# Expert tiles of two 64-row halves, with an expert each, in a fused recurrence and mixture-of-experts kernel on one Trainium2 core

## The chip, the cores and the metric

The kernel runs on one core of a Trainium2 chip (trn2). Its time is the device time of one launch in microseconds; the value compared is the median of several runs. Engines are named as the profile names them: PE is TensorE (PEld its weight loads), DVE VectorE, ACT ScalarE, POOL GpSimd and SP SyncE.

## The reference

Everything is fp32. The input `x` has 4 batches of 1024 tokens of 128 values. The first layer is a gated linear recurrence over tokens with 16 heads of 8 x 8 state; only the last third of a tripled output is used, so that only one token in three gets a sum from it. The second layer is a mixture of 16 experts of which each token takes one, and a shared FFN that all tokens take:

```python
x = x + _L0_attn_ref(_layernorm(x), ...)          # the recurrence
x = x + _L0_ffn_ref(_layernorm(x), ...)

def _L0_ffn_ref(hidden_states, w_router, gate_up_proj, down_proj, w_gate, w_up, w_down):
    logits = x @ w_router.T                         # 16 experts
    _, top_idx = jax.lax.top_k(logits, 1)
    scores = jax.nn.sigmoid(logits) * mask          # mask: one-hot of top_idx
    masked_inputs = scores.T[:, :, None] * x[None, :, :]
    gate_up = jnp.einsum('eth,ehf->etf', masked_inputs, gate_up_proj)   # 128 -> 2 * 256
    gate, up = jnp.split(gate_up, 2, axis=-1)
    expert_out = jnp.einsum('etf,efh->eth', up * silu(gate), down_proj) # 256 -> 128
    shared = silu(x @ w_gate.T) * (x @ w_up.T) @ w_down.T
    return shared + expert_out.sum(axis=0)
```

## The kernel before

**Two sets of tokens.** Tokens that the recurrence adds nothing to (OTHERS, 2728 rows) can pass through the mixture of experts early. The rest (MIXED, 1368 rows) can only do so after it. Rows are scattered with indirect DMAs into a list sorted by expert, in which each expert's part begins at a new tile of 128 rows, so that a tile has one expert. The class `Tokens` (L41) allots tiles for the worst case: `need = (valid - E) // P + E`, rounded up to a pair (`U` = 2): 38 tiles for OTHERS and 26 for MIXED, which makes 19 and 13 pairs. A table `te` of the tiles' experts is worked out on DVE (`tile_bases` L1457, `route` L1511, `route_others_ends` L1498).

**A pair of tiles** goes through all engines. SP loads it from the sorted list (`load` L578, `load_rows` L735), PE transposes it (`x_transposes`, L2241), ACT copies the result out (`copy_x`, L1055). PE multiplies each tile by its expert's gate and up weights (`gate_up`, L2247: 128 rows to 512 columns, `gu` is picked with a register that `next_experts` loads from the table, L2232), ACT takes the silu of one half (`silu`, L1061), DVE multiplies it with the other (`gate`, L1582), PE transposes (`h_transposes`, L2254), ACT copies (`copy_h`, L1065), PE multiplies by the down weights (`down`, L2264), and ACT copies the result out (`copy_y`, L1070), or DVE adds it to the shared FFN's part (`add_base`, L1906). An fp32 matmul is two passes on PE, and a record in the trace is a pass, so that "x2" at L2247 is one tile.

PE's order within a pair is written out by hand:

```python
if ahead:                                   # pairs(run), L2273
    next_experts(run, i, k + 1)
    gate_up(run, i, k + 1, (k + 1) % 2, 0)
h_transposes(run, i, k)
if ahead:
    gate_up(run, i, k + 1, (k + 1) % 2, 1)
if ahead > 1:
    x_transposes(run, i, k + 2, k % 2, loaded(i, k + 2))
down(run, i, k, now if ahead else then)
```

**Three runs of pairs.** `RUNS` puts the 32 pairs in three places.

1. Twelve OTHERS pairs (`BESIDE`) beside *the chain*, in which DVE carries the states of 32 chunks forward in 63 steps, each a multiply (L1796) and a reduce (L1801). POOL puts one more operand in place for each step (L1358), a step ahead of DVE's reduce, which waits for it (`s_cb`); POOL's copy in turn waits for an earlier reduce (`s_ca`). DVE does the gate of pair k after chain step 36 + 3k (`beside`, L1773), and those of the last pairs after the chain.
2. Seven OTHERS pairs in *the second recurrence* of 11 steps after the chain, one a step. A step is products on DVE (L1689), sums over them on PE (`forward`, L2303 to L2308, the last of them with a term that ACT makes, `v_term` L1110), and an update on DVE (L1703 to L1710). A pair begins in one step and ends in the next (`step`, L2310), with its matmuls between the two `forward`s and behind them. Among the steps stand matmuls for the recurrence's output (`output`, L2341) with 32 columns of weights each, four of them side by side in column tiles.
3. All 13 MIXED pairs at *the end*, one behind the other. DVE adds the shared part, POOL scatters the rows to the output (L1410), and SP stores rows of OTHERS in between (`store_others`, L745).

Of the kernel before, what the change touches and what calls it, by code (L numbers as in the profile page):

```python
# [17 lines left out]
C = 32  # L18
P = 128
# [15 lines left out]
U = 2  # L35


class Tokens:
# [34 lines left out]
def constants():  # L73
# [22 lines left out]
    parts["tile_rows"] = np.tile(P * np.arange(OTHERS.tiles)[None, :], (P, 1))  # L96
    parts["tile_row"] = P * p[:, None]
# [124 lines left out]
def build(nc, a, out, xs, ys, scr):  # L222

    ctx = ExitStack()
    with ctx:
# [133 lines left out]
        for t in (MIXED, OTHERS):  # L359
# [22 lines left out]
            if t is MIXED:  # L382
                q["r_te"], q["r_tf"] = take(t.tiles * E), take(t.tiles)
            else:
                q["r_te"], q["r_tf"] = take(E), take(1)
# [15 lines left out]

            q["te"] = sb("te_" + t.name, [1, t.tiles // U * 4], I32)

# [15 lines left out]
        def xT_shared(t, g):  # L419
# [14 lines left out]
                                                           ].rearrange("p (b u d) -> p b u d", b=DEEP, u=U)  # L434
        e_to = sb("e_to", [P, MIXED.tiles // U, U], I32)
# [26 lines left out]
        def b_out_of(b):  # L462
# [22 lines left out]
        s_to, s_sent = sem("s_e_tokens"), two("s_e_sent")  # L485
        s_rv, s_rg = sem("s_route_vector"), sem("s_route_gpsimd")
# [9 lines left out]
        BESIDE = 12  # L496
        RUNS = [Run(OTHERS, 0, BESIDE, 0, (0, 0)),
                Run(OTHERS, BESIDE, both - BESIDE, BESIDE, ((BESIDE + 1) // 2, BESIDE // 2)),
                Run(MIXED, 0, MIXED.tiles // U, both, ((BESIDE + 1) // 2 + both - BESIDE, BESIDE // 2))]
        block = ctx.enter_context(nc.Block())  # L500
# [92 lines left out]
        def _(sp):  # L593
# [162 lines left out]
            stores = [(b, part) for b in range(B) for part in range(5)]  # L756
            for k in range(DEEP):
                load_rows(k)
            for k in range(2, run.n):
# [4 lines left out]
                if k >= 3:  # L764
                    for b, part in stores[2 * k - 6:2 * k - 4]:
# [5 lines left out]
        def _(act):  # L771
# [343 lines left out]
            def step(i, begins, ends, more=True):  # L1115
# [6 lines left out]
                if begins:  # L1122
                    copy_x(run, i, 0, 0)
                if ends:
# [5 lines left out]

            v_term(0, 0)
            step(0, True, False)
# [42 lines left out]
        def _(pool):  # L1175
# [173 lines left out]

            pool.wait_ge(s_xz, 48)  # L1350
            pool.wait_ge(s_idx, 1)
            for m in range(1, 2 * C):
# [6 lines left out]
                if m in SCATTER_AT:  # L1359
                    scatter_tile(OTHERS, SCATTER_AT.index(m))  # L1360
                if m == C + ENDS[1] + 5:
# [53 lines left out]
        def _(dve):  # L1415
# [41 lines left out]
            def tile_bases(q):  # L1457

                en = lambda ap: ap.rearrange("p (e n) -> p e n", e=E)
                link(V.tensor_scalar(q["r_ni"], q["r_sum"], float(P - 1), None, ALU.add))  # L1460
                link(V.tensor_scalar(q["r_ni"], q["r_ni"], 7, 7, ALU.logical_shift_right, ALU.logical_shift_left))
# [4 lines left out]
            def route_part(part):  # L1466
# [27 lines left out]
                if part == 9:  # L1494
                    link(V.tensor_scalar(q["r_te"], q["r_ti"], c["tile_row"], None, ALU.is_le))
                    V.tensor_reduce(q["r_tf"], q["r_te"], AX.X, ALU.add).then_inc(s_rv, 1)

            def route_others_ends():  # L1498
# [8 lines left out]
                V.tensor_scalar(q["te"][:].rearrange("p (m u) -> p m u", u=4)[:, :, 0:U],  # L1507
                                bank[b][0:1, 0:t.tiles].rearrange("p (m u) -> p m u", u=U), float(E - 1), None, ALU.min
                                ).then_inc(s_taken[b], 1)

            def route(t):  # L1511
# [42 lines left out]
                link(V.tensor_tensor(te, q["r_ti"][0:1].unsqueeze(1).to_broadcast([1, t.tiles, E]),  # L1554
                                     c["tile_rows"][0:1, 0:t.tiles].unsqueeze(2).to_broadcast([1, t.tiles, E]), ALU.is_le))
                link(V.tensor_reduce(q["r_tf"][0:1], te, AX.X, ALU.add))
                V.tensor_scalar(q["te"][:].rearrange("p (m u) -> p m u", u=4)[:, :, 0:U],
                                q["r_tf"][0:1].rearrange("p (m u) -> p m u", u=U), float(E - 1), None, ALU.min
# [323 lines left out]
            route(MIXED)  # L1882
            for g in range(1, len(MIXED.groups)):
# [7 lines left out]

            dve.wait_ge(s_gat[0], 16 * AHEAD)
# [543 lines left out]
```

## Time and profile before

| | |
|---|---|
| median of 3 runs | 582.58 us (581.49 to 583.02) |
| span of the profiled execution | 578.3 us |
| PE busy | 513.8 us, 89% of the span |
| DVE busy | 465.3 us, 80% |
| POOL busy | 391.1 us, 68% |
| ACT busy | 275.4 us, 48% |
| pairs beside the chain | about 330 to 376 us of the span |
| second recurrence | about 376 to 472 us |
| MIXED pairs | about 517 to 568 us |

The span is the time from the first to the last instruction of one profiled execution; the measured time has some microseconds around it. The busy share of an engine is a mean over stages which different engines end, so it doesn't say what bounds a stage. That is read from the chain of waits, which follows the work that ended last back in time, and from the spacing of an instruction that comes once in every round of a loop.

### The profile page before, as it was taken

The numbers are of one execution on the slowest core, as the hardware profiler recorded it, in microseconds if no ns is written. First come the engines' busy times: TensorE is split into PE (matmuls) and PEld (weight loads), VectorE is DVE, ScalarE is ACT, GpSimd is POOL, SyncE is SP. The second block draws the span as 40 slices with busy tenths as digits, with TensorE's granted clock in tenths as the row PEclk, the third lists the DMA queues.
The fourth block names the chain that finished last, engine by engine and source line by source line (L and its number), as shares of the span: only waits on it lengthen the run. The fifth ranks groups of instructions, "written<-read, shape, count | busy, mean of one in ns | idle before, by whom it ended". The sixth has DMA issues, their size and how long they took to land.

```text
span 578.3 us, 7106 instructions
## 1 busy us (share of the span) xinstructions
PE 513.8 (89%) x1883; PEld 272.4 (47%) x1883; DVE 465.3 (80%) x782; ACT 275.4 (48%) x579; POOL 391.1 (68%) x401
## 2 busy tenths in 40 slices
PE   3799999999999999889888898989999999789992
PEld 2544434445554534344355555544554346446552
DVE  4889999998999999999788898589999888524331
ACT  3657655455554645333254266554554435614341
POOL 3288788978787878875697433347767767576554
PEclk9999999999999999999899999999999999999997
DMA  6910125930000378000261123311100001143440
GB/s 173 213 48 18 37 66 143 302 97 1 1 0 1 96 237 284 0 1 1 61 168 38 47 57 93 97 36 29 36 28 10 10 1 47 64 151 104 109 115 0
DMA packets 42411, 43.65 MB, mean 75 GB/s; under 512 B 4776, under 2 KB 35622, under 8 KB 41992
## 3 DMA queue, kind: packets, MB, share of 16 engines
q1 hardware_dynamic: 38212, 36.66, 23.6%
q0 software_dynamic: 3120, 6.09, 3.7%
q10 hardware_dynamic: 1040, 0.43, 0.3%
q8 instruction: 17, 0.28, 0.2%
q14 instruction: 22, 0.18, 0.1%
HBM read 24.79 MB, written 19.37 MB: 76 GB/s over the span
## 4 chain that ended last, share of the span: by engine, by line
PE 60%; DVE 18%; issue 8%; POOL 6%; ACT 5%; DMA 2%; POOLq 0%; SPq 0%; DVEq 0%; ACTq 0%
PE ps L2247 9%; DVE grown L1696 6%; PE ps L2196 6%; PE ps L2264 5%; PE ps L2206 5%; PE ps L2197 5%; POOL grown L1293 4%; DVE ps L1730 3%; PE ps L2305 3%; PE ps L1952 3%; PE ps L2308 3%; PE ps L2306 3%; PE ps L2178 2%; PE ps L2254 2%; PE ps L2164 2%
## 5 line engine op out<-in xcount | busy, mean ns | idle before, releaser
L1696 DVE TENSOR_TENSOR grown<-ps,steps 128x1536 f32<-128x1536 f32 x64 | 112.2, 1752 | 1.7
L1293 POOL TENSOR_TENSOR grown<-grown 128x512 f32<-128x512 f32 x64 | 80.6, 1268 | 41.7 <-DVE grown L1718 41.1
L2196 PE MATMUL ps<-grown,cst 128*128 128x512 f32 x128 | 69.4, 624 | 11.9 <-DVE grown L1696 11.5
L2247 PE MATMUL ps<-steps 128*128 x128 | 65.8, 610 | 5.6 <-issue 4.9
L1038 ACT ACTIVATE uv<-ps 128x512 f32<-128x512 f32 x64 | 38.1, 597 | 65.5 <-DVE grown L1718 64.1
L1172 POOL TENSOR_TENSOR uv<-uv,steps 128x512 f32<-128x512 f32 x64 | 67.5, 1075 | 0.0
L2197 PE MATMUL ps<-grown,cst 128*128 128x512 f32 x128 | 66.1, 598 | 0.0
L2206 PE MATMUL ps<-uv,cst 128*128 128x512 f32 x128 | 60.4, 594 | 0.1
L1381 POOL TENSOR_TENSOR early<-state,qT 128x512 f32<-128x512 f32 x22 | 37.7, 1712 | 32.2 <-DVE state L1710 32.2
L1582 DVE TENSOR_TENSOR e_h<-rk,ps 128x256 f32<-128x256 f32 x64 | 25.3, 418 | 36.9 <-PE ps L2254 20.1
L1718 DVE TENSOR_TENSOR grown<-ps,steps 128x512 f32<-128x512 f32 x64 | 43.5, 680 | 5.6 <-PE ps L2196 5.0
L1724 DVE TENSOR_TENSOR ps<-ps,steps 128x512 f32<-128x512 f32 x64 | 44.2, 691 | 1.8 <-PE ps L2197 1.7
L1730 DVE TENSOR_TENSOR ps<-ps,grown 128x512 f32<-128x512 f32 x60 | 41.6, 693 | 4.2 <-POOL grown L1293 3.1
L1061 ACT ACTIVATE rk<-ps 128x256 f32<-128x256 f32 x64 | 23.9, 384 | 39.6 <-PE ps L2247 38.7
L2196 PEld LDWEIGHTS ps<-grown,cst 128*128 128x128 f32 x128 | 21.7, 191 | 43.2 <-DVE grown L1696 30.8
L1410 POOL DMA_INDIRECT out<-e_y,e_to x26 | 25.8, 991 | 21.8 <-DVE e_y L1906 17.5
L2197 PEld LDWEIGHTS ps<-grown,cst 128*128 128x128 f32 x128 | 24.6, 192 | 31.2 <-issue 31.2
L2264 PE MATMUL ps<-steps,e_hT 128*128 x256 | 35.9, 283 | 3.4 <-ACT e_hT L1065 3.4
L2206 PEld LDWEIGHTS ps<-uv,cst 128*128 128x128 f32 x128 | 24.2, 190 | 30.9 <-issue 29.8
L1358 POOL COPY early<-early 128x32 f32<-128x32 f32 x63 | 20.8, 338 | 24.9 <-DVE early L1801 24.5
L2264 PEld LDWEIGHTS ps<-steps,e_hT 128*128 128x128 f32 x256 | 31.5, 191 | 9.9 <-issue 8.9
L1110 ACT ACTIVATE uv<-steps,cst 128x128 f32<-128x128 f32 x88 | 30.6, 511 | 8.4 <-PE ps L2308 8.4
(258 smaller groups left out, 1045.8 us busy)
## 6 DMA issues: line engine op xcount, KB each, us to landing
steps<-gate_up_proj SPq DMA_DIRECT2D x1, 4096.0 KB, 15.6
slot_rows<-no_row SPq DMA_DIRECT2D x1, 3469.5 KB, 15.8
steps<-slot_rows SPq DMA_DIRECT2D x13, 257.0 KB, 3.0
xs_others<-zeros SPq DMA_DIRECT2D x1, 2496.0 KB, 10.9
steps<-xs_others SPq DMA_DIRECT2D x19, 128.0 KB, 2.2
ys_others<-e_y SPq DMA_DIRECT2D x19, 128.0 KB, 1.8
early<-chain_m SPq DMA_DIRECT2D x4, 512.0 KB, 6.3
xf<-x SPq DMA_DIRECT2D x4, 495.0 KB
```

Source lines behind the costliest of these rows:

```text
L1038: S.activation(ucopy[:, h], bank[2 * h + 1], ACT.Copy).then_inc(s_uc[h], 1)
L1172: return G.tensor_tensor(wide(dst, w), wide(src, w), per_col(tile, k, 1, h, w), ALU.mult)
L1293: G.tensor_tensor(decayed[:, h], decayed[:, h], work[:, h, 1], ALU.add).then_inc(s_add[h], 1)
L1696: V.tensor_tensor(grown[:, :, h].rearrange("p e (x w) -> p e x w", w=HD), st, per_col(tile, FF, 3, h, HD), ALU.mult).then_inc(s_prod[h], 1)
L1718: V.tensor_tensor(wide(work[:, h, 1], HD), wide(ps[h][:, 1], HD), per_col(tile_of(i), PP, 1, h, HD), ALU.mult).then_inc(s_uterm[h], 1)
L1724: V.tensor_tensor(wide(bank[2 * h], HD), wide(bank[2 * h], HD), per_col(tile_of(i), K, 1, h, HD), ALU.mult).then_inc(s_term[h], 1)
L1730: V.tensor_tensor(dst, bank[2 * h], decayed[:, h], ALU.add).then_inc(s_state[h], 1)
L2196: T.matmul(bank[2 * h + 1], c["block"], work[:, h, 1], start=True, stop=True).then_inc(s_usum[h], 1)
L2197: T.matmul(bank[2 * h], c["minus"], work[:, h, 0], start=True, stop=True).then_inc(s_red[h], 1)
L2206: T.matmul(bank[4 + h], c["ident"], vterm[:, h], start=i in (0, L1), stop=i + 1 in (L1, NT)).then_inc(s_ba[h], 1)
L2247: T.matmul(b_gu(run, b)[u], e_xT[:, b, u], gu[:, bass.ds(ex * (2 * F), 2 * F)], start=True, stop=True).then_inc(s_eg, 1)
L2264: ins = T.matmul(b_y(run, k % 2)[:, u * D:(u + 1) * D], e_hT[:, u, f * P:(f + 1) * P], dw[:, bass.ds(ex[u] * F + f * D, D)], start=(f == 0 ...
```

## The change

A tile of 128 rows is now two halves of 64 rows (`SUB`), and each half has an expert of its own. An expert's part of the sorted list begins at a new half. 58 halves are needed for OTHERS and 37 for MIXED: 30 and 20 tiles, 15 and 10 pairs, 25 in all. Ten OTHERS pairs lie beside the chain, five in the second recurrence, and ten MIXED pairs at the end.

On PE each gate_up of 128 rows becomes two matmuls of 64 rows to 512 columns, the lower half's to output partitions 0 to 63 and the upper half's to 64 to 127; each of the four matmuls in `down` also becomes two. The lower half's expert weights are picked with a register as before. The upper half's are copied to a buffer at a fixed place ahead of time, 128x512 and 128x256 for each tile, and PE waits for the copies (`s_upper`). The copies are made by POOL beside the chain (in its loop of chain copies, at steps 30 + 3k and 35 + 3k), by ACT in the second recurrence (between `copy_x` and `copy_h`), and by DVE at the end. Each group of copies first loads two registers from the table, which now has four experts per pair. SP stores three pieces of OTHERS rows per MIXED pair, before two.

```diff
 class Tokens:
-        self.need = (valid - E) // P + E
-        self.tiles = -(-self.need // U) * U
+        self.need = (valid - E) // SUB + E
+        self.tiles = -(-self.need // (2 * U)) * U
+        self.subs = 2 * self.tiles
...
-        BESIDE = 12
+        BESIDE = 10
...
+        def upper_copied(run, k, down):
+            first = 2 * run.g0
+            if not down:
+                return first + max(2 * k, 1)
+            return first + min(2 * k + 3, 2 * run.n)
+
+        def upper_experts(engine, run, k, regs):
+            engine.load(regs, fb[run.t.name]["te"][0:1, (k + run.first) * 4 + U:(k + run.first) * 4 + 2 * U])
+            return [engine.snap(r, min_val=0, max_val=E - 1) for r in regs]
...
                 if k >= 3:
-                    for b, part in stores[2 * k - 6:2 * k - 4]:
+                    for b, part in stores[3 * k - 9:3 * k - 6]:
                         store_others(b, part)
...
+            def upper_gate_up(i):
+                g = i + run.g0
+                act.wait_ge(s_eg, (g - 1) * U)
+                for u, ex in enumerate(upper_experts(act, run, i, expert)):
+                    ins = S.activation(w_gu_others[:, i % 2, u], gu[:, bass.ds(ex * (2 * F), 2 * F)], ACT.Copy)
+                ins.then_inc(s_upper, 1)
...
+            def upper_gate_up(k):
...
+                if k >= 2:
+                    pool.wait_ge(s_eg, (k - 1) * U)
+                for u, ex in enumerate(upper_experts(pool, RUNS[0], k, expert)):
+                    ins = G.tensor_copy(w_gu_others[:, k % 2, u], gu[:, bass.ds(ex * (2 * F), 2 * F)])
+                ins.then_inc(s_upper, 1)
+
+            def upper_down(k):
...
+                if k >= 2:
+                    pool.wait_ge(s_ey, k - 1)
+                for u, ex in enumerate(upper_experts(pool, RUNS[0], k, expert)):
+                    ins = G.tensor_copy(w_dw_others[:, k % 2, u], dw[:, bass.ds(ex * F, F)])
+                ins.then_inc(s_upper, 1)
+
+            UPPER_GATE_UP_AT = [30 + 3 * k for k in range(BESIDE)]
+            UPPER_DOWN_AT = [35 + 3 * k for k in range(BESIDE)]
...
             def pair(i, k, ahead):
+                if ahead > 1:
+                    upper_gate_up(k + 2)
                 if ahead:
                     gate(RUNS[2], i, k + 1, (k + 1) % 2)
+                if ahead:
+                    upper_down(k + 1)
                 add_base(i, k)
...
-                T.matmul(b_gu(run, b)[u], e_xT[:, b, u], gu[:, bass.ds(ex * (2 * F), 2 * F)],
+                T.matmul(b_gu(run, b)[u][0:SUB], e_xT[:, b, u, 0:SUB], gu[:, bass.ds(ex * (2 * F), 2 * F)],
+                         start=True, stop=True)
+                if not u:
+                    pe.wait_ge(s_upper, upper_copied(run, i + k, False))
+                T.matmul(b_gu(run, b)[u][SUB:], e_xT[:, b, u, SUB:], upper(run)[0][:, (i + k) % 2, u],
                          start=True, stop=True).then_inc(s_eg, 1)
...
+                pe.wait_ge(s_upper, upper_copied(run, i + k, True))
                 for u in range(U):
+                    y = b_y(run, k % 2)[:, u * D:(u + 1) * D]
                     for f in (0, 1):
-                        ins = T.matmul(b_y(run, k % 2)[:, u * D:(u + 1) * D], e_hT[:, u, f * P:(f + 1) * P],
-                                       dw[:, bass.ds(ex[u] * F + f * D, D)], start=(f == 0), stop=(f == 1))
+                        T.matmul(y[0:SUB], e_hT[:, u, f * P:f * P + SUB], dw[:, bass.ds(ex[u] * F + f * D, D)],
+                                 start=(f == 0), stop=(f == 1))
+                        ins = T.matmul(y[SUB:], e_hT[:, u, f * P + SUB:(f + 1) * P],
+                                       upper(run)[1][:, (i + k) % 2, u, f * D:(f + 1) * D], start=(f == 0), stop=(f == 1))
```

How the instructions stand on two engines, before and after the change, in program order. The names are operation, output and inputs; an ISA row is a wait or a register's work. First PE in one pair beside the chain, before (`steps` holds the expert weights, `ps` is PSUM, `cst` the identity matrix):

```order
L2232 TENSOR_LOAD te_others
L2247 ISA
L2247 MATMUL ps<-steps 128x512
L2254 MATMUL ps<-cst,e_h 128x128 x4
L2247 ISA
L2247 MATMUL ps<-steps 128x512
L2241 MATMUL ps<-cst,steps 128x128 x2
L2259 ISA
L2264 ISA
L2264 MATMUL ps<-steps,e_hT 128x128
```

And the same stretch with the change (`early` and `uv` hold the copies of the upper halves' weights); this is the last pair of the run, which has no transposes of another pair (L2356) ahead of its down:

```order
L2347 TENSOR_LOAD te_others
L2362 ISA
L2362 MATMUL ps<-steps 64x512
L2366 MATMUL ps<-early,steps 64x512
L2373 MATMUL ps<-cst,e_h 128x128 x4
L2362 ISA
L2362 MATMUL ps<-steps 64x512
L2366 MATMUL ps<-early,steps 64x512
L2378 ISA
L2385 ISA
L2385 MATMUL ps<-steps,e_hT 64x128
L2387 MATMUL ps<-uv,e_hT 64x128
```

Each 128-row matmul has become two 64-row matmuls in a row, with transposes of full width between them as before.

POOL beside the chain, before (chain copies L1358, and the DMAs that scatter rows before the chain's second half and take states out in it):

```order
L1358 COPY early<-early 128x32
L1187 DMA xs_others<-state,slots_others 4992x128
L1358 COPY early<-early 128x32 x26
L1337 DMA chain_s<-early 1024x1x64
L1358 COPY early<-early 128x32 x4
```

And with the change (the chain copy is now L1442):

```order
L1442 COPY early<-early 128x32 x2
L528 TENSOR_LOAD te_others
L529 ISA
L1428 COPY uv<-steps 128x256
L1428 ISA
L1428 COPY uv<-steps 128x256
L1442 COPY early<-early 128x32
L528 TENSOR_LOAD te_others
L529 ISA
L1418 COPY early<-steps 128x512
L1418 ISA
L1418 COPY early<-steps 128x512
```

In every three chain copies POOL now has two groups, each of a register load and two weight copies, which stood nowhere in the kernel before.

## Rows read from the trace of the kernel before

**Rows 1.** the chain of waits beside the chain: start us, us, what (one pair)
```profile
337.26 1.12 PE ps L2247 x2
338.38 0.44 PE ps L2254 x4
338.82 0.86 PE ps L2247 x2
339.68 0.22 PE ps L2241 x2
339.90 0.97 PE ps L2264 x8
340.87 0.17 issue
```

**Rows 2.** VectorE's timeline beside the chain, the gates: start us, us, engine, line, operation, out<-in
```profile
333.83 0.74 DVE L1582 TENSOR_TENSOR e_h<-rk,ps 128x256 f32<-128x256 f32 x2
...
337.35 0.74 DVE L1582 TENSOR_TENSOR e_h<-rk,ps 128x256 f32<-128x256 f32 x2
...
367.73 0.74 DVE L1582 TENSOR_TENSOR e_h<-rk,ps 128x256 f32<-128x256 f32 x2
```

**Rows 3.** the chain of waits, last stage
```profile
523.93 1.12 PE ps L2247 x2
...
562.91 1.12 PE ps L2247 x2
```

**Rows 4.** busy time by window: us, then PE, PEld, DVE, ACT, POOL, PEclk, DMA share, GB/s
```profile
273.80:275.90 2.10, 0.02 (x1) 0.00 (x0) 2.10 (x3) 0.21 (x1) 2.10 (x3) 1.00 0.00 0
277.00:281.00 4.00, 4.00 (x7) 1.34 (x6) 3.35 (x6) 0.60 (x1) 2.37 (x3) 0.57 0.00 0
517.00:568.00 51.00, 46.32 (x227) 29.28 (x228) 17.18 (x39) 21.52 (x52) 28.92 (x41) 1.00 0.42 109
```

**Rows 5.** the chain of waits, second recurrence
```profile
426.09 1.13 PE ps L2305 x2
...
434.81 1.12 PE ps L2305 x2
```

**Rows 6.** TensorE's timeline at the recurrence's end, matmuls and then one weight load
```profile
453.04 1.02 PE L2308 MATMUL ps<-uv,cst 128*128 128x512 f32 x2
454.00 3.79 PE L2341 MATMUL ps<-early,cst 128*32 128x512 f32 x16
457.71 1.13 PE L2305 MATMUL ps<-grown,cst 128*128 128x512 f32 x2
...
454.88 0.15 PEld L2341 LDWEIGHTS ps<-early,cst 128*32 128x32 f32 x4 [0.73 <-issue]
```

**Rows 7.** GpSimd's timeline beside the chain
```profile
333.02 0.50 POOL L1358 COPY early<-early 128x32 f32<-128x32 f32 x1 [0.52 <-DVE early L1801]
334.04 0.24 POOL L1358 COPY early<-early 128x32 f32<-128x32 f32 x1 [0.51 <-DVE early L1801]
```

**Rows 8.** GpSimd's timeline at the start
```profile
1.23 3.62 POOL L1178 MEMSET xf<- 128x4224 f32 x1
...
6.95 0.29 POOL L1182 COPY wge<-wgs 128x128 f32<-128x128 f32 x1 [1.80 <-DMA wgs<-Wg]
```

**Rows 9.** the page's costliest groups: operation, xcount | busy us, mean ns | idle before
```profile
L1293 POOL TENSOR_TENSOR grown<-grown 128x512 f32<-128x512 f32 x64 | 80.6, 1268 | 41.7 <-DVE grown L1718 41.1
...
L1718 DVE TENSOR_TENSOR grown<-ps,steps 128x512 f32<-128x512 f32 x64 | 43.5, 680 | 5.6 <-PE ps L2196 5.0
```

**Rows 10.** TensorE's register loads: xcount, ns min/median/max, first to last start, forms
```profile
L2232 PEldq TENSOR_LOAD <-te_others x19: 532/537/970, 329.0 to 432.6; - x19
```

**Rows 11.** ScalarE's timeline in a step of the second recurrence
```profile
420.70 0.60 ACT L1065 ACTIVATE e_hT<-ps 128x512 f32<-128x512 f32 x1 [2.92 <-PE ps L2254]
```

**Rows 12.** all engines' timeline, second recurrence's start
```profile
376.19 3.99 DVE L1689 TENSOR_TENSOR grown<-state,steps 128x1024 f32<-128x1024 f32 x2
...
379.53 1.12 PE L2305 MATMUL ps<-grown,cst 128*128 128x512 f32 x2 [0.47 <-ACT e_y L1070]
```

More of the change, by code:

```diff
@@ L35 @@
 U = 2
+SUB = P // 2
 class Tokens:
@@ L95, in constants @@
     parts["prefer"] = np.tile(E - np.arange(E)[None, :], (P, 1))
-    parts["tile_rows"] = np.tile(P * np.arange(OTHERS.tiles)[None, :], (P, 1))
-    parts["tile_row"] = P * p[:, None]
+    parts["sub_rows"] = np.tile(SUB * np.arange(MIXED.subs)[None, :], (P, 1))
+    parts["sub_row"] = SUB * p[:, None]
     at, n = {}, 0
@@ L382, in build @@
             if t is MIXED:
-                q["r_te"], q["r_tf"] = take(t.tiles * E), take(t.tiles)
+                q["r_te"], q["r_tf"] = take(t.subs * E), take(t.subs)
             else:
@@ L499, in build, with upper @@
                 Run(MIXED, 0, MIXED.tiles // U, both, ((BESIDE + 1) // 2 + both - BESIDE, BESIDE // 2))]
+        def upper(run):
+            return (w_gu_mixed, w_dw_mixed) if run.t is MIXED else (w_gu_others, w_dw_others)
+        def upper_copied(run, k, down):
[6 more added lines that the diff above has]
+            return [engine.snap(r, min_val=0, max_val=E - 1) for r in regs]
         block = ctx.enter_context(nc.Block())
@@ L1123, in step @@
                     copy_x(run, i, 0, 0)
+                    if i + 1 < run.n:
+                        upper_gate_up(i + 1)
+                    upper_down(i)
                 if ends:
@@ L1129, in step, with upper_down @@
                     copy_y(run, i, -1, 0, i * 16 + 16 * run.base[0])
+            expert = [act.alloc_register(f"upper{u}") for u in range(U)]
+            def upper_gate_up(i):
[4 more added lines that the diff above has]
+                ins.then_inc(s_upper, 1)
+            def upper_down(i):
+                g = i + run.g0
+                act.wait_ge(s_ey, g - 1)
+                for u, ex in enumerate(upper_experts(act, run, i, expert)):
+                    ins = S.activation(w_dw_others[:, i % 2, u], dw[:, bass.ds(ex * F, F)], ACT.Copy)
+                ins.then_inc(s_upper, 1)
+            assert BESIDE % 2 == 0
             v_term(0, 0)
+            act.wait_ge(s_upper, 2 * run.g0)
+            upper_gate_up(0)
             step(0, True, False)
@@ L1882, in _, with upper_gate_up, upper_down @@
             route(MIXED)
+            expert = [dve.alloc_register(f"upper{u}") for u in range(U)]
+            dve.wait_ge(s_te, 1)
+            def upper_gate_up(k):
+                if k >= 2:
+                    dve.wait_ge(s_eg, (k - 1 + RUNS[2].g0) * U)
+                for u, ex in enumerate(upper_experts(dve, RUNS[2], k, expert)):
+                    ins = V.tensor_copy(w_gu_mixed[:, k % 2, u], gu[:, bass.ds(ex * (2 * F), 2 * F)])
+                ins.then_inc(s_upper, 1)
+            def upper_down(k):
+                if k >= 2:
+                    dve.wait_ge(s_ey, k - 1 + RUNS[2].g0)
+                for u, ex in enumerate(upper_experts(dve, RUNS[2], k, expert)):
+                    ins = V.tensor_copy(w_dw_mixed[:, k % 2, u], dw[:, bass.ds(ex * F, F)])
+                ins.then_inc(s_upper, 1)
             for g in range(1, len(MIXED.groups)):
```

50 lines of the change are left out of this document (40 added, 10 removed).

## The prediction

> **What bounds the kernel now.** I read the chain of waits first, stretch by stretch, because the change touches three stages that end differently; then the spacing of one repeated instruction in each stage, which gives its period; then single instructions, for prices that the change needs.
>
> Beside the chain (the stretch in which DVE runs the 63-step recurrence and TensorE the first OTHERS pairs) the chain of waits runs almost wholly on PE: one pair is gate_up 1.12, transposes 0.44, gate_up 0.86, transposes 0.22, down 0.97 and 0.17 of issue, 3.78 us [rows 1]. DVE's gates confirm it: nine intervals of three chain steps take 367.73 - 333.83 = 33.90, 3.77 each, while two gates can stand 3.52 apart (333.83 to 337.35), so DVE is close behind PE [rows 2]. In the last stage, the MIXED pairs, the first gate_up comes round 10 pairs later after 562.91 - 523.93 = 38.98, 3.90 a pair, again on PE [rows 3]. There PE works 46.3 of 51.0 us and DVE only 17.2 [rows 4]. In the second recurrence a step takes 434.81 - 426.09 = 8.72, and its forward matmuls are on the chain [rows 5]; the pair fills PE between them. So all three stages pay for what a pair costs PE. A pair saved is worth 3.8 to 3.9 at the end, but next to nothing where a recurrence runs anyway.
>
> **Part by part: the last stage.** 13 MIXED pairs become 10: 3 x 3.90 = -11.7. What does a pair cost now? Each gate_up of 128 rows (two passes of 512 columns) becomes two of 64 rows, four passes in two column tiles; down likewise. Whether the halves overlap is not shown directly. The nearest rows are the 16 narrow passes of L2341 (32 columns of weights each, four tiles): 3.79 in all, their loads after the first in fours 0.90 apart, so four passes cost two wide ones (2 x 0.43, from 0.86 for the gate_up of [rows 1]) [rows 6]. I read this as: two tiles run side by side at full rate, and take a split gate_up as no longer than the whole one. The lower end is no growth; the upper end, a narrow pass that itself takes 0.90, is rival 2.
>
> What is left is the change of tile width. From wide to narrow: the last wide passes would be done at 453.04 + 2 x 0.43 = 453.90, the narrow start at 454.00: 0.10. From narrow to wide: 454.00 + 4 x 0.90 = 457.60, the wide start at 457.71, 0.11 late, and its first two passes take 1.13 where two in full flow take 1.02: another 0.11 [rows 6]. The order above gives narrow gate_up, wide transposes, narrow gate_up, wide transposes, narrow down: two changes each way, 2 x 0.10 + 2 x 0.22 = 0.64. A part may hide in the 0.17 of issue; I take 0.6 a pair. The Trainium skill ("TensorEngine Tiling (Array Packing)", Tiling Modes, Key Properties) says that tiles work independently, loads and matmuls in parallel, but that changing the tiling mode drains TensorE; the rows agree in kind, and by the first half of the rule alone the change would gain its whole 11.7 here. Nine intervals of 0.6 are 5.4 and the first pair adds 0.3: the last stage gives -11.7 + 5.7 = **-6.0**. DVE's copies there (four a pair; a 128x512 DVE instruction takes at most 0.68 [rows 9]) add under 2.8 us a pair to 17.2/13 = 1.3, 4.1 in 4.5: just covered.
>
> **Beside the chain.** Ten pairs, not twelve, but the chain's 63 steps set the length, so no pair is worth anything unless it was the pace-setter. POOL copies the weights in the chain loop, between its chain copies. In three steps POOL then has: three chain copies of 0.24 to 0.50, 1.24 [rows 7]; two copies 128x512 and two 128x256. The trace of before has no such copy on POOL. Its 128x128 copy takes 0.29 and its memset 3.62 for 4224 columns, 0.857 ns a column [rows 8]: 0.62 and 0.40, together 2.04. Memset reads nothing, so this is the low end; the high end is a two-input 128x512 at 1.27 [rows 9], 3.8 together. I take the low one, as the 128x128 copy is the nearest row. Two register loads: 0.54 each as on PE [rows 10], 1.07. One wait of 0.51 on DVE of the three [rows 7]. Sum 4.86 for three steps, above PE's 3.77 + 0.6 = 4.37: **POOL becomes the pace-setter**, and DVE's reduce waits for its chain copy. Nine intervals: 9 x (4.86 - 3.77) = +9.8. The copies ahead of the first gate are one more such stretch: +1.1.
>
> After the chain, pairs 10 and 11 no longer stand ahead of forward(0). It starts at 379.53, after ACT's e_y, while half of the products' 3.99 from 376.19 is done by 378.19: -1.3 [rows 12]. But PE now does nothing from pair 9 to forward(0). After an earlier stretch without PE work (273.8 to 275.9) the granted clock was 0.57 over 4.0 us [rows 4], about 4.0 x 0.43 = 1.7 lost; I take +1.5. This stage: 9.8 + 1.1 - 1.3 + 1.5 = **+11.1**.
>
> **Second recurrence.** Five steps instead of seven have a pair; each has one change of width and back more than it can hide, 0.32: **+1.6**. ScalarE's copies (0.6 each by its 128x512 eviction) lie in the 2.92 that it waits for PE ahead of copy_h [rows 11]: nothing, and if that cover goes, copy_h is late and down with it.
>
> The table's third store per pair, the finer tile arithmetic and the doubled expert table: nothing, as they lie under the stages above; SP's queue has no row on any chain here.
>
> **Sum**: -6.0 + 11.1 + 1.6 = +6.7. The profiled execution spans 578.3; the median of the three runs is 582.58, 4.3 above it. 578.3 + 6.7 + 4.3 = **589.3 us**.
>
> **Rivals.** With x the growth of a pair on PE and POOL kept below PE's pace, the sum is 9.5x (last stage) + 9x (chain) + 2.5x (recurrence) - 11.7 - 1.3 + 1.5 = 21x - 11.5.
>
> *Rival 1, faster.* The width changes hide behind the 0.17 of issue and the waits before gate_up, x = 0.2, and POOL's copies run in its gaps (it idles 0.5 before each chain copy [rows 7]), so it stays within 3.97 a pair. 21 x 0.2 - 11.5 = -7.3: 575.3. It decides from x below about 0.5. For it: narrow passes that overlap, and 11.7 that is certain. Against: the 0.22 after L2341, and POOL's sum. 0.23. Near its border (x about 0.55, POOL in step) the sum is nil: no change, 0.12.
>
> *Rival 2, the halves do not overlap.* A narrow pass takes 0.90, or the two go one after the other: gate_up + 4 x 0.47 = 1.9, down + 0.9, width 0.6, x = 3.4: +60, 642. For it: one group of four in 0.90 could be read as 0.90 a pass. Against: nothing else explains 16 in 3.79 unless four run at once. 0.15.
>
> *Rival 3, POOL's copies hold up DVE.* The chain copy takes 0.24 or 0.50 [rows 7], the longer ones where DVE's multiply runs. If one waits for the other for a whole instruction, the multiply stands still for 2.04 in three steps: 3.52 + 2.04 = 5.56, 9 x (5.56 - 4.86) = 6.3 more, 595.6. The Trainium skill ("SBUF — State Buffer", SBUF: two separate sides) says that VectorE and GpSimd share a port pair under an exclusive lock, which a VectorE operation with two SBUF inputs contends for with a GpSimd operation that reads SBUF, and whoever starts first keeps it for the whole instruction; the two lengths of the chain copy agree. 0.13.
>
> That the halves need more than 25 pairs is excluded: the numbers of tiles are fixed by the worst case in the code.
>
> **How the numbers follow.** Forecast 0.37 (own range 585 to 595: POOL 0.5 a pair either way), rival 1 0.23, no change 0.12, rival 3 0.13, rival 2 0.15. The range goes from 573 (x = 0.1) to 612: POOL's upper price, 1.78 x 9 = 16 more, and x = 0.9, 6 more. It leaves out rival 2 and 0.05. A measurement here can tell about 0.3% (1.7 us) from no change. Faster 0.23, the same 0.12, slower 0.65.
>
> **What would show it.** Beside the chain: gates 4.9 apart per three steps, the reduce waiting for POOL; 4.4 would mean that PE sets the pace, 5.6 rival 3. POOL's 128x512 copy near 0.62. Last stage: the first gate_up every 4.5; 4.1 is rival 1, over 7 is rival 2. Two 64-row matmuls that start together and end 0.9 later show the overlap. PE idle before forward(0), with a clock near one half after it. Steps of the second recurrence with a pair 0.3 longer. The prediction is wrong if pairs take their old time, or if the chain's steps keep 3.77.

## The result, and the profile after

The changed kernel takes 577.08 us (median of 4 runs, 576.93 to 577.53) against 582.67 for the kernel before on the same chip: a ratio of 0.9913, 95% interval 0.9897 to 0.9928. It is 5.6 us faster, where 6.7 us slower was forecast. Its profiled execution spans 575.2.

The profiled executions can't simply be subtracted. The one of the kernel before spans 578.3; 23 later runs of it on one chip span 578.3 to 582.4, and what lies around the span is 1.8 to 1.9 in each, not 4.3. The two kernels were therefore profiled once more on one chip, at spans of 581.9 and 575.6. Stage by stage, in microseconds:

| stretch | before | changed | difference | forecast |
|---|---|---|---|---|
| start to the first gate | 333.76 | 334.95 | +1.2 | +1.1 |
| nine gate intervals | 33.92 | 36.84 | +2.9 | +9.8 |
| tenth gate to the second recurrence's products | 8.43 | 7.52 | -0.9 | with the next |
| first step's products to the last step's | 87.21 | 88.41 | +1.2 | -1.3 + 1.5 + 1.6 = +1.8 in both |
| last step to the MIXED pairs' first transposes | 55.42 | 55.24 | -0.2 | 0 |
| MIXED pairs to the end | 63.16 | 52.64 | -10.5 | -6.0 |

The sum is -6.3, and two rows carry the miss: the MIXED pairs and the chain.

The chain of waits through one pair beside the chain, with the change (start, length, what), answers to [rows 1] ("..." stands for lines left out):

```profile
341.96 0.45 PE ps L2362
...
342.42 0.42 PE ps L2362
...
342.85 0.59 PE ps L2373 x4
343.44 0.57 PE ps L2362
...
344.02 0.42 PE ps L2362
...
344.44 0.37 PE ps L2356 x2
344.81 0.25 PE ps L2385
...
345.84 0.54 PE ps L2362
```

And TensorE's timeline at the first gate_up of a MIXED pair:

```profile
534.87 0.64 PE L2362 MATMUL ps<-steps 128*64 x1
534.87 0.64 PE L2366 MATMUL ps<-steps 128*64 128x512 f32 x1
535.34 0.59 PE L2362 MATMUL ps<-steps 128*64 x1
535.35 0.59 PE L2366 MATMUL ps<-steps 128*64 128x512 f32 x1
```

The lower half's pass (L2362) and the upper half's (L2366) start together, and the next two 0.47 later: two 64-row halves run side by side in the time of one whole tile. The pair takes 345.84 - 341.96 = 3.88, not 3.78. The changes of width are there: transposes 0.59 for 0.44, the second gate_up 0.57 + 0.42 = 0.99 for 0.86, the other transposes 0.37 for 0.22, down 344.81 to 345.84 = 1.03 for 0.97, in all 0.49. But the first gate_up takes 0.87 for 1.12, and the 0.17 of issue before it is gone: 0.42 comes back.

GpSimd's timeline in the same stretch, and the times of its copies and of its register loads (count, least/median/most ns):

```profile
343.70 0.45 POOL L1442 COPY early<-early 128x32 f32<-128x32 f32 x1
345.19 1.17 POOL L1418 COPY early<-steps 128x512 f32 x2 [1.04 <-PE ps L2366]
346.29 0.60 POOL L1442 COPY early<-early 128x32 f32<-128x32 f32 x2
346.80 0.75 POOL L1428 COPY uv<-steps 128x256 f32 x2
347.47 0.46 POOL L1442 COPY early<-early 128x32 f32<-128x32 f32 x1
349.14 1.17 POOL L1418 COPY early<-steps 128x512 f32 x2 [1.21 <-PE ps L2366]
```

```profile
L1418 POOL COPY early<-steps x20: 616/622/814, 326.3 to 362.8; 128x512 f32 x20
L1428 POOL COPY uv<-steps x20: 397/404/622, 332.3 to 368.5; 128x256 f32 x20
L528 POOLq TENSOR_LOAD <-te_others x20: 503/508/958, 325.4 to 367.4; - x20
```

The copies cost what was forecast, 0.62 and 0.40. A round has two register loads of 0.51, and they lie differently. The one for the down copies begins at 345.9, while POOL copies, and no gap follows it. The one for the gate_up copies stands behind a wait for PE, as the copy may not overwrite a buffer that PE still reads. The register loads between 344.2 and 345.1 us:

```profile
L528 POOLq TENSOR_LOAD <-te_others x1: 517/517/517, 344.5 to 344.5; - x1
```

PE's gate_up ends at 344.02 + 0.42 = 344.44, then the load begins, and the copy follows at 345.19. The timeline puts the whole 1.04 before the copy down to PE, but POOL is free from 344.15 (343.70 + 0.45): some 0.3 are the wait for PE and 0.7 the load with the register work behind it. In the next round, 3.95 later, the 1.21 are some 0.5 and 0.7 (its load begins at 348.5). The lateness is passed on, as DVE's timeline shows in the same steps:

```profile
345.47 0.74 DVE L1670 TENSOR_TENSOR e_h<-rk,ps 128x256 f32<-128x256 f32 x2
346.13 0.51 DVE L1884 TENSOR_TENSOR early<-wnat,early 128x256 f32<-128x256 f32 x1
346.84 0.45 DVE L1889 TENSOR_REDUCE early<-early 128x32 f32<-128x288 f32 x1 [0.21 <-POOL early L1442]
```

The chain copy behind the late weight copy keeps the reduce waiting 0.21, and the multiply takes 0.51 where 0.42 is usual. Over the nine gate intervals of this profile DVE's reduces wait 3.78 for POOL. But 2.28 of that stand in the kernel before as well, behind a DMA that POOL issues there (L1337):

```profile
356.18 0.45 DVE L1801 TENSOR_REDUCE early<-early 128x32 f32<-128x288 f32 x1 [1.65 <-POOL early L1358]
367.36 0.45 DVE L1801 TENSOR_REDUCE early<-early 128x32 f32<-128x288 f32 x1 [0.63 <-POOL early L1358]
```

These are the only waits that DVE's timeline shows in the nine intervals before. Seven of the intervals are 3.51 or 3.52 long, and 9 x 3.52 + 2.28 = 33.96, which leaves 0.06 to the measured 33.90.

### The profile page after: what moved, and what is told of

It is laid out like the page before. It is cut to its first block, busy times and chain, and to the rows that moved or that the text cites. A ratio compares the mean times of both kernels' runs of the same rounds, so it can differ in the third digit from the quotient of the medians.

```text
span 575.2 us, 7512 instructions
## 1 busy us (share of the span) xinstructions
PE 501.8 (87%) x2057; PEld 249.5 (43%) x2057; DVE 472.6 (82%) x805; ACT 273.1 (47%) x567; POOL 403.2 (70%) x432
## 4 chain that ended last, share of the span: by engine, by line
PE 53%; DVE 22%; issue 8%; POOL 8%; ACT 5%; DMA 2%; POOLq 1%; SPq 0%; DVEq 0%; ACTq 0%
PE ps L2362 7%; DVE grown L1784 6%; PE ps L2311 5%; PE ps L2321 5%; PE ps L2312 5%; POOL grown L1349 4%; DVE ps L1818 3%; PE ps L2067 3%; PE ps L2385 3%; PE ps L2293 3%; PE ps L2428 2%; PE ps L2279 2%; PE ps L2429 2%; PE ps L2373 2%; PE ps L2280 2%
## 5 line engine op out<-in xcount | busy, mean ns | idle before, releaser
L2311 PE MATMUL ps<-grown,cst 128*128 128x512 f32 x128 | 68.5, 616 | 12.4 <-DVE grown L1784 12.0
L2312 PE MATMUL ps<-grown,cst 128*128 128x512 f32 x128 | 65.4, 592 | 0.0
L1469 POOL TENSOR_TENSOR early<-state,qT 128x512 f32<-128x512 f32 x22 | 39.8, 1809 | 32.9 <-DVE state L1798 32.9
L2362 PE MATMUL ps<-steps 128*64 x100 | 53.1, 629 | 1.5 <-issue 1.4
L2428 PE MATMUL ps<-grown,cst 128*128 128x512 f32 x44 | 25.8, 671 | 12.9 <-DVE grown L1777 12.8
L1777 DVE TENSOR_TENSOR grown<-state,steps 128x1024 f32<-128x1024 f32 x22 | 29.3, 1336 | 7.6 <-DVEq L1898 7.1
L1889 DVE TENSOR_REDUCE early<-early 128x32 f32<-128x288 f32 x63 | 28.5, 453 | 7.7 <-POOL early L1442 5.8
L1498 POOL DMA_INDIRECT out<-e_y,e_to x20 | 20.1, 1003 | 19.4 <-DVE e_y L2017 16.4
L1093 ACT ACTIVATE rk<-ps 128x256 f32<-128x256 f32 x50 | 18.8, 384 | 29.4 <-PE ps L2366 29.1
L1670 DVE TENSOR_TENSOR e_h<-rk,ps 128x256 f32<-128x256 f32 x50 | 19.5, 416 | 15.1 <-ACT rk L1093 13.7
```

The source lines that it names most:

```text
L1469: G.tensor_tensor(qs[:, i, h], state[:, h].rearrange("p (x v) -> p x v", v=4), qT[:, i * P:(i + 1) * P].unsqueeze(2).to_broadcast([P, P, 4 ...
L2311: T.matmul(bank[2 * h + 1], c["block"], work[:, h, 1], start=True, stop=True).then_inc(s_usum[h], 1)
L2312: T.matmul(bank[2 * h], c["minus"], work[:, h, 0], start=True, stop=True).then_inc(s_red[h], 1)
L2362: T.matmul(b_gu(run, b)[u][0:SUB], e_xT[:, b, u, 0:SUB], gu[:, bass.ds(ex * (2 * F), 2 * F)], start=True, stop=True)
```

## The experiments

Each kernel was timed beside the kernel before; ratios are to that, with 95% intervals. "Nine intervals" are the ten gates beside the chain, 36.28 to 36.84 in the changed kernel and 33.9 before. Short names are those of the expectations: e4 is the first run under "Register loads twice", e5 "Zeros for an idle TensorE", e8 the run after it, e10 "Pairs without the halves' price".

### The kernels once more

No edit.

> The kernel before once more, unchanged, for the spans and clocks of its own runs: its profiled execution spanned 578.3 us with a clock of 1.00 until its last stage, 4.3 below the median, while the changed kernel's spans stand only 2.0 below its times. Theory: the run profiled first was a quick one, and the others of the kernel before span 580 or so, 2 below their times, the two more lying in stretches at half the clock. Rival: what lies around the span differs between the kernels by 2 us.

> The changed kernel once more, unchanged, beside the others on one chip. Expected if the first comparison holds: a ratio of 0.991 +- 0.002 to the kernel before; where it lies at 0.988, the stretch at half the clock in its first MIXED pairs, which no other variant's trace has shown, comes and goes.

The kernel before: 582.21, spans 578.8 to 582.0, each 1.8 to 1.9 below its time, so that the first profile, at the low end of these, explains the 4.3. The profiled one shows what that first profile lacked, busy times by window (us, then PE, PEld, DVE, ACT, POOL; granted clock third from the end):

```profile
520.00:524.00 4.00, 4.00 (x7) 1.60 (x7) 0.84 (x2) 1.15 (x3) 3.09 (x4) 0.59 0.44 135
```

That is the first MIXED pairs at half clock, after PE had waited for a DMA. The changed kernel has such a stretch too (below). It repeated at 577.60, ratio 0.9913 (0.9879 to 0.9948). That the stretch comes and goes is shown by e4 below, whose instructions turned out to be the changed kernel's own: its profile lacks it, and its ratio is 0.9887.

### Ten MIXED pairs in the kernel before

```diff
-                Run(MIXED, 0, MIXED.tiles // U, both, ...)]
+                Run(MIXED, 0, 10, both, ...)]
-                    for b, part in stores[2 * k - 6:2 * k - 4]:
+                    for b, part in stores[3 * k - 9:3 * k - 6]:
```

> The kernel before with 10 MIXED pairs for 13 (and three stores of OTHERS rows a pair for two); it leaves out the last three MIXED pairs and their rows. The prediction's term: 3 x 3.90 = 11.7 us less and nothing else, 570.7 for a median of 582.4. Rival: with fewer pairs the stores, the DMAs or DVE's additions between the pairs end the stage instead, and less than 10 us are gained.

571.18, ratio 0.9806 (0.9773 to 0.9839), against 582.89: 11.7 less, with an interval of 9.4 to 13.2. By the profiles of the same chip, 11.6 of it lie between the first MIXED transposes and the end (51.59 for 63.16). The term stands, and the third store per pair is free.

### Whole tiles

```diff
-                T.matmul(b_gu(run, b)[u][0:SUB], e_xT[:, b, u, 0:SUB], gu[...])
-                T.matmul(b_gu(run, b)[u][SUB:], e_xT[:, b, u, SUB:], upper(run)[0][:, (i + k) % 2, u])
+                T.matmul(b_gu(run, b)[u], e_xT[:, b, u], gu[:, bass.ds(ex * (2 * F), 2 * F)])
```

(and `down` likewise)

> The changed kernel with every tile multiplied whole by its lower half's expert, in one 128-row matmul, and with the copies and the waits for them kept: it leaves out the upper halves' own experts. The prediction's theory (each change of tile width costs PE 0.10 or 0.22 us, 0.6 a pair): the MIXED pairs come 0.6 us closer than in the changed kernel, 3.3 instead of 3.88, and the run is about 5.5 us faster. The theory read from the changed kernel's trace (two halves take the time of one whole tile and the width changes cost nothing net): the MIXED pairs stay 3.8 to 3.9 apart and the time stays within 1.5 us.

573.96, ratio 0.9862 (0.9839 to 0.9884). The ten MIXED results now come in 33.99 us from first to last, 34.13 to 34.59 in the changed kernel's profiles: at most 0.07 a pair, where 0.6 was forecast. With whole tiles the slow first gate_up and the issue before it are back (chain of waits, MIXED pairs):

```profile
531.97 0.41 issue
532.37 1.12 PE ps L2364 x2
```

So it is the halves that had closed these gaps. The issue is longer here than before, mostly 0.25 to 0.41, as the waits for the copies are kept; but e10, which has neither, takes 33.90 from the first result to the last, and the kernel before with ten MIXED pairs 34.07. The halves cost at most 0.08 a pair by any of the three. Against e4 on the same chip (575.62) the time is 1.7 less, near what my reading allowed; the nine intervals, 35.60 for 36.83, hold 1.2 of it.

### Short copies on GpSimd

```diff
+                    n = 2 * F if k < 2 else 4
-                    ins = G.tensor_copy(w_gu_others[:, k % 2, u], gu[:, bass.ds(ex * (2 * F), 2 * F)])
+                    ins = G.tensor_copy(w_gu_others[:, k % 2, u, 0:n], gu[:, bass.ds(ex * (2 * F), n)])
```

(and the down copies likewise)

> The changed kernel with POOL's weight copies cut to 4 columns from the third pair on (the upper halves of these pairs use old weights); waits, register loads and instruction counts stay. The prediction's theory (POOL's own length sets the pace beside the chain, 2.04 of 4.86 us are copies): three chain steps fall by far, from what the copies add; all ten gates' nine intervals, 36.3 us in the changed kernel, should fall by more than 4 us only if copies are the pace-setter. The theory read from the trace (POOL's copy begins late because it waits for PE to free its buffer, and then holds up the chain copy by about 0.2 us in every third step): nine intervals of about 34 us, 2 to 2.5 less, as in the kernel before; and if it is the wait alone and not the copy's length that holds the chain up, they stay at 36.

575.02, ratio 0.9892 (0.9862 to 0.9922), 0.6 below e4. Nine intervals are 35.62, 0.7 to 1.2 less and between my two cases: the early intervals fall to 3.51, but later the chain still waits behind POOL (0.32 twice, 1.88 and 1.48). These waits are 4.00 in all, 1.72 more than in the kernel before, and 35.62 - 33.90 is 1.72 too. POOL still stands idle ahead of each short gate_up copy, waiting for PE and making its register load:

```profile
349.08 0.53 POOL L1419 COPY early<-steps 128x4 f32 x2 [1.84 <-PE ps L2368]
```

So both this lateness and the copies' length count. DVE's multiplies over the nine intervals (window, its length, busy time and count), before, changed and with short copies:

```profile
333.83:367.73 33.90, 11.46 (x27) 1.00 0.29 80
```

```profile
334.45:370.73 36.28, 12.50 (x27) 1.00 0.26 70
```

```profile
334.38:370.00 35.62, 11.43 (x27) 1.00 0.26 70
```

So 1.0 of the changed kernel's nine intervals is the multiply itself, which stretches beside POOL's long copies and doesn't beside short ones. With the 1.5 that the reduces wait longer for POOL (3.78 for 2.28) this makes 2.5, where 36.28 lies 2.4 above 33.90.

### Register loads twice

```diff
+                upper_experts(pool, RUNS[0], k, again)
                 for u, ex in enumerate(upper_experts(pool, RUNS[0], k, expert)):
```

> The changed kernel with each register load of POOL's copies made twice (nothing left out). The prediction's theory (a load holds POOL for its 0.54 us, in series with the copies): 1.07 us more in every three chain steps, nine intervals of 36.3 + 9.6 = 46 us, and a run slower by about 10 us. The theory read from the trace (the queue makes the load while POOL still executes the instruction before, or waits for PE): nine intervals stay within 1.5 us of 36.3 and the time within 1.5 us.

575.62, ratio 0.9887 (0.9857 to 0.9917), and nine intervals of 36.83. This run says nothing of its question: nothing reads the second load, the build dropped it, and the trace has 20 loads on POOL as before. It serves as a third run of the changed kernel. With one register of each load in use, both stay:

```diff
-                for u, ex in enumerate(upper_experts(pool, RUNS[0], k, expert)):
+                first, second = upper_experts(pool, RUNS[0], k, again), upper_experts(pool, RUNS[0], k, expert)
+                for u, ex in enumerate((first[0], second[1])):
```

> The changed kernel with two register loads ahead of each of POOL's groups of copies, one register of each in use, so that the second load is really made (in the run before of this name, e4, the build had dropped it, as nothing read it). Nothing is left out. The prediction's theory (a load of 0.51 holds POOL in series): nine gate intervals grow by up to 2 x 0.51 x 9 = 9.2 from 36.3 to 36.8. The theory read from the trace (the queue makes the load beside POOL's execution, while POOL copies or waits for PE): they stay within 1.5 us.

578.41, ratio 0.9926 (0.9904 to 0.9949). The loads of this kernel:

```profile
L528 POOLq TENSOR_LOAD <-te_others x40: 502/509/945, 325.0 to 369.2; - x40
```

Nine intervals are 37.85, so 18 more loads of 0.51, 9.2 us, cost the chain 1.0 to 1.6, less than a fifth of their length. That is not because they all lie beside POOL's work. Ahead of its gate_up copies POOL stands idle about as long as in the changed kernel, but now for the loads alone:

```profile
346.06 1.17 POOL L1420 COPY early<-steps 128x512 f32 x2 [1.01 <-issue]
```

The added load takes up time in which POOL had waited for PE. Of the 1.07 that the prediction put in series in every three steps, one load lies beside the copies and the other in this idle time.

### Zeros for an idle TensorE

```diff
+            keep_busy(3, 7, HALF)
             step(0, True, False)
...
+                    if t is MIXED and g == 0:
+                        keep_busy(7, 5, HALF // 2)
...
-            keep_busy(1, 9, HALF)
+            keep_busy(1, 11, HALF)
```

> The changed kernel with matmuls of zeros that nothing reads, in three places where PE has nothing to do: seven ahead of the second recurrence, five of half width ahead of the shared FFN's down matmuls of the first MIXED group, and two more ahead of the MIXED pairs. Theory that the granted clock's falls to one half (380 to 384, 498 to 500 and 524 to 528 us of the changed kernel's trace) follow PE's idle time and cost what the slower matmuls show: clock 1.00 in these stretches, and about 0.6 to 2 + 1.5 + 2.5 = 4 to 6 us faster. Rival: these stretches are bound by DMAs and DVE anyway, or the added matmuls delay the first real one: within 1.5 us, or slower.

573.40, ratio 0.9848 (0.9826 to 0.9870): 2.2 us below e4 on the same chip, and some 4 below runs of the changed kernel with the half-clock stretch ahead of the MIXED pairs. Windows of the changed kernel, and then of this one (clock third from the end):

```profile
377.00:380.00 3.00, 0.00 (x0) 0.00 (x0) 1.22 (x1) 0.83 (x3) 1.32 (x2) 0.62 0.22 57
380.00:384.00 4.00, 3.01 (x4) 1.49 (x5) 2.88 (x2) 0.00 (x0) 1.80 (x1) 0.50 0.00 0
524.00:528.00 4.00, 4.00 (x12) 0.87 (x8) 1.11 (x3) 0.93 (x3) 3.08 (x4) 0.57 0.33 102
```

```profile
380.00:384.00 4.00, 4.00 (x11) 1.83 (x10) 3.18 (x2) 0.00 (x0) 2.10 (x2) 1.00 0.00 0
524.00:528.00 4.00, 4.00 (x32) 1.87 (x30) 2.40 (x8) 2.07 (x5) 2.44 (x5) 1.00 0.17 49
```

With PE at work before, 380 to 384 and 524 to 528 run at 1.00 (the second does so in e4 too, without added matmuls). First step's products to the last step's take 87.64 (88.95 in e4), last step to first MIXED transposes 54.02 (55.26). Those to the first result take 7.21, no less than e4's 7.23; the changed kernel's second profile, with the half-clock stretch, has 9.14 there. So 2.5 is what the matmuls of zeros show on this chip, in the first two places.

### The same, and GpSimd's copies a step later

```diff
-            UPPER_GATE_UP_AT = [30 + 3 * k for k in range(BESIDE)]
-            UPPER_DOWN_AT = [35 + 3 * k for k in range(BESIDE)]
+            UPPER_GATE_UP_AT = [31 + 3 * k for k in range(BESIDE)]
+            UPPER_DOWN_AT = [36 + 3 * k for k in range(BESIDE)]
```

> The changed kernel with the added matmuls of zeros of the run before (e5), and with POOL's weight copies one chain step later (31 + 3k and 36 + 3k). Theory: POOL's chain copy is late by 0.2 us in every third step because the gate_up copy ahead of it waits for PE's last use of the buffer; a step later PE has long freed it: the five waits of 0.20 are gone, nine gate intervals take 1 us less than in e5, and the time is up to 1 us below e5's. Rival: PE itself is the pace (3.87 a pair), so that DVE waits elsewhere or PE waits for the later copies: no difference, or slower.

572.46, ratio 0.9820 (0.9784 to 0.9856), 5.1 below the changed kernel on the same chip and the quickest here that leaves nothing out. The waits of 0.20 are gone, and yet the nine intervals are 36.84, as before. The rival was right on the number, but not for its reason. DVE's multiplies over the nine intervals, then its timeline and POOL's in one step:

```profile
334.57:371.41 36.84, 15.69 (x27) 1.00 0.27 71
```

```profile
339.07 0.73 DVE L1884 TENSOR_TENSOR early<-early 128x256 f32<-128x256 f32 x1
339.84 0.45 DVE L1889 TENSOR_REDUCE early<-early 128x32 f32<-128x288 f32 x1
340.39 0.43 DVE L1884 TENSOR_TENSOR early<-wnat,early 128x256 f32<-128x256 f32 x1
...
338.36 1.17 POOL L1418 COPY early<-steps 128x512 f32 x2
```

The multiply behind the gate now meets POOL's copies (338.36 to 339.53) and takes 0.73; the reduce behind it keeps its 0.45. All 27 multiplies take 15.69 for 11.46, while the reduces' waits for POOL fall from 3.78 to 0.96. This is the mechanism of rival 3, at 0.47 in three steps where rival 3 had 2.04. The Trainium skill ("SBUF — State Buffer", SBUF: two separate sides) describes it as a lock on a shared port pair, for a VectorE operation with two SBUF inputs; this trace agrees, in that the two-input multiply grows and the one-input reduce does not. What was saved in waits came back as longer multiplies. The 0.9 below the run before lies in the second recurrence (86.43 for 87.64 from products to last step): there the seven added matmuls had themselves met a low clock and taken 7.58, and here they take 6.28.

### Pairs without the halves' price

Whole tiles as above, and no copies, loads or waits for them on any engine.

> The changed kernel's 25 pairs without the price of the halves: whole tiles, and no copies, register loads for copies or waits for them on any engine; it leaves out the upper halves' own experts. It measures what fewer pairs are worth and what the halves cost. If the price read so far is all (halves 0.09 a pair on PE, POOL coupled to PE beside the chain): nine gate intervals of 33.9 as in the kernel before, MIXED pairs 3.8 to 3.9 apart, time some 3 to 4 us below the changed kernel (574), and no more, since PE's idle time and slow clock ahead of the second recurrence remain. By the prediction's sum the halves cost 5.7 + 10.9 + 1.6 = 18 us, so that the time would be near 560.

570.33, ratio 0.9801 (0.9779 to 0.9822). The gates (DVE's timeline, first and tenth):

```profile
334.54 0.74 DVE L1661 TENSOR_TENSOR e_h<-rk,ps 128x256 f32<-128x256 f32 x2
...
368.45 0.74 DVE L1661 TENSOR_TENSOR e_h<-rk,ps 128x256 f32<-128x256 f32 x2
```

Nine intervals of 33.91, as in the kernel before. So the changed kernel's 36.8 is the halves' doing, and none of it comes from having fewer pairs. By the ratios (0.9887 to 0.9913 against 0.9801) the halves' whole price is 5 to 6.5 us, where the prediction's sum had 18. By spans (575.6 in the changed kernel's second profile, and 568.5) it is 7.1: 3.3 until the tenth gate, 2.6 between the first MIXED transposes and the first MIXED result (1.9 of it the half-clock stretch, as e4 has 7.23 there for 9.14), and 1.2 in the rest.

### Gates and copies one and two pairs later

```diff
-        BEGIN, SHARED_EVERY, PAIRS_FROM, PAIR_EVERY = 3, 5, 33, 3
+        BEGIN, SHARED_EVERY, PAIRS_FROM, PAIR_EVERY = 3, 5, 36, 3
-            UPPER_GATE_UP_AT = [30 + 3 * k for k in range(BESIDE)]
+            UPPER_GATE_UP_AT = [33 + 3 * k for k in range(BESIDE)]
```

(39 and 36 in the second; the down copies move along, those that fall past the chain follow the states' DMAs, ACT's state copies come one or two pairs earlier, and the matmuls of zeros are kept)

> The changed kernel with matmuls of zeros as in e5 (five, not seven, ahead of the second recurrence), and with the gates and POOL's copies three chain steps (one pair) later, ACT's state copies one pair earlier in its order: one gate falls after the chain, into the 7 us in which DVE and PE wait for the states' DMAs. Theory (the chain waits for PE's pairs through DVE's gates and POOL's buffers): the chain ends 1 to 2 us earlier and so does all that follows, 570.5 to 571.5 where e8 has 572.5. Rival: PE's pairs fill that gap and delay the second recurrence's first matmuls by as much: no gain.

> As e9a with six chain steps (two pairs) later and three matmuls of zeros, so that two gates fall after the chain as in the kernel before. Theory: the chain ends 2 to 3 us earlier than in e5 and e8 (near 368.5 where those end at 372), 569.5 to 571. Rival: the last pairs, 3.9 each, reach beyond the products of the second recurrence (some 378), and the gain is lost again.

576.71, ratio 0.9906 (0.9880 to 0.9931), and 576.48, 0.9913 (0.9885 to 0.9940): both 3 us above e5, from which they start. My theory fell. The chain ends at 373.4 and 372.4, not earlier, as DVE still waits behind POOL in it (0.76 twice, 1.07 and 1.71 in the first of the two), and the pairs after it then run into the second recurrence. So the gates' place is not what holds the chain up. What is left of my theory is POOL's place between PE and DVE, which these two runs don't test by itself, as POOL's copies moved along with the gates.

## Why the prediction was wrong, point by point

**The last stage** was right in its first term and wrong in its second. Three pairs are worth 11.7 (ten MIXED pairs in the kernel before, alone: 11.7). That halves run side by side held as well. The step that failed is "0.6 a pair" for the changes of width. Each change costs about what was read from [rows 6] (0.49 in the pair above), but they do not add to the pair, as the slow first gate_up and the 0.17 of issue are gone. What is left is 0.1 by the chain of waits, and at most 0.08 by the runs with whole tiles. I had written that a part may hide in the issue, and took 0.04 for it where 0.42 hid.

**Beside the chain**, "POOL becomes the pace-setter" at 4.86 for three steps was wrong, and with it +9.8. Its copies were sized to the hundredth from [rows 8]. But in a round of 3.95 POOL is idle 1.21, so that its own work takes 2.74. Of the two register loads (1.07) one lies beside the copies; the other comes after PE's release and adds 0.7 with the register work behind it. Together that is 3.4, below the 3.88 of a pair on PE, and the rest of the round is POOL's wait for PE. The base was misread too: [rows 2] do not confirm PE's pace. Two of the nine intervals hold waits for POOL of 1.65 and 0.63, the others are DVE's own 3.51 or 3.52, and that their mean of 3.77 lies at PE's 3.78 is chance or comes by a way that no run here shows. Of the 1.2 ahead of the first gate 0.8 stands in the run without copies too (334.54), so that "one more such stretch" was mostly no cost of the copies either. What costs 2.9 instead was partly in rival 3, partly in no case: POOL's gate_up copy waits for PE's buffer and then for its register load, the chain copies behind it come late, and DVE's multiplies stretch. Runs without copies (33.91), with short ones (35.62) and with later ones (36.84) show both parts; and taking off one alone did not help here, because copies moved away from the wait fell on the multiply. How the lateness divides between PE's buffer and the load that follows it stays open: no run moves the load ahead of the wait.

**After the chain**, -1.3 and +1.5 held nearly in size. In the first profiles forward(0) starts 2.21 behind the products (380.99 after 378.78) where it was 3.34: -1.1. PE then runs at 0.50 from 380 to 384: from the first step's products to the second's takes 9.55 (10.24 in e4), and 7.72 in e8 at a clock of 1.00, so that the low clock costs 1.8 to 2.5. That the products themselves begin 0.9 earlier behind the tenth gate was not forecast. The second recurrence's +1.6 was too much: from the step after the products to the last it took 78.25 before and 78.71 in the changed kernel's first profile, +0.5.

**The number.** The likeliest case and its sign were wrong. Rival 1 (575.3), which lies 1.8 from the measured time, has the right mechanism for PE, with x = 0.1 in place of 0.2; for POOL it is right in that POOL keeps near PE's pace, and wrong in that this costs nothing. By its formula, 21 x 0.1 - 11.5 = -9.4, the time would be 573.2; of the 4 us above that, 2.0 lie in the nine intervals (2.9 for the formula's 0.9) and 1.2 ahead of the first gate. The measured time lies inside the range of 573 to 612 only because the range takes in rival 1's side; the forecast's own mechanism has no part in that. The base of 4.3 around the span was a step with a hidden error: one low span set beside a median. It didn't move the forecast, as the median was kept, but stage times were read from a run without the half-clock stretch ahead of the MIXED pairs.

## What to carry to other kernels

Before a cost is added to a stage, look for the gap that it would fill: a narrow matmul right behind another made the engine's start-up and issue gaps disappear, and with whole tiles they came back. Work that is given to an engine between two others should be read for its waits as well as for its length, since a buffer's release and a shared port pass one engine's pace on to the next. Look also at what stands behind a wait in program order: the register load behind the wait for PE began only when PE had released the buffer, while the other lay beside a copy. And when one wait is taken away, see what moves into its place: here the late copy became a longer multiply, and the time stayed.

## What had not been expected of the hardware

- Two 64-row matmuls, one in each half of the output's partitions, start within 0.01 us and take the time of one 128-row matmul, pass by pass (0.42 to 0.47 for 0.43).
- A register load of 0.51 us on GpSimd's queue lies beside its copies where the queue is not waiting (345.9), and leaves GpSimd idle where it stands behind a wait (344.5, 0.7 until the copy). 18 more of them cost the chain 1.0 to 1.6 us.
- VectorE's two-input multiply of 0.42 takes up to 1.68 beside GpSimd's copies, while the one-input reduce stays at 0.45.
- TensorE's granted clock fell to half after idle stretches (0.50 from 380 to 384, behind 7.09 us without a matmul), and some 10 us of useless matmuls (at full clock 7 x 0.86, 5 x 0.43 and 2 x 0.86) in three places made the kernel 2.2 us faster than e4, and some 4 faster than runs with the half-clock stretch ahead of the MIXED pairs.
